# The end of the last feed-forward part in another order, and the first one's expert sums on two other engines

## What was changed

In the first feed-forward part ScalarE multiplies each expert's output by its gate into a buffer (`weighted`, in the space of U), and GpSimd adds the four parts together and to X. In the last part, the first batch's hidden products, its gate rows and half of its spread gates move into the last attention slots, on other PSUM banks (`H1_BANKS`). Its outputs come between the second batch's projection and transposes. The second batch's hidden products, shared expert, gate rows and spread gates follow one another; its outputs go chunk by chunk into four banks, beginning with the tail, and are added and stored in two halves. Each batch has a tail buffer of its own.

```diff
+H1_BANKS = (3, 4, 7, 0)
-START_HIDDEN1 = (CROSS1_START + 4 * ITEMS, 0)
+START_HIDDEN1 = (CROSS1_START + 4 * ITEMS - 5, 0)
...
-            for b in range(B):
-                sp.wait_ge(x_final, b + 1)
-                sp.dma_start(out_v[b], X[:, tiles(b), :]).then_inc(written, 16)
+            sp.wait_ge(x_final, 1)
+            sp.dma_start(out_v[0], X[:, tiles(0), :]).then_inc(written, 16)
+            for t in (0, 2):
+                sp.wait_ge(x_final, 2 + t // 2)
+                sp.dma_start(out_v[1][:, t:t + 2, :], X[:, TB + t:TB + t + 2, :]).then_inc(written, 16)
... GpSimd
+                pool.wait_ge(base_ready, b + 1)
+                for t in range(TB):
+                    k = TB * b + t
+                    w, xt = weighted[t % 2], X[:, k, KEEP:D]
+                    pool.wait_ge(y_used, k + 1)
+                    nc.gpsimd.tensor_tensor(w[:, 0:2 * OC], w[:, 0:2 * OC], w[:, 2 * OC:4 * OC], ALU.add).then_inc(y_halved, 1)
+                    pool.wait_ge(y_halved, k + 1)
+                    for i in range(2):
+                        nc.gpsimd.tensor_tensor(xt, xt, w[:, OC * i:OC * i + OC], ALU.add).then_inc(y_added, 1)
+                        pool.wait_ge(y_added, 2 * k + i + 1)
... ScalarE
+            def outputs(b, t):
+                k = TB * b + t
...
+                if k >= 2:
+                    act.wait_ge(y_added, 2 * (k - 1))
+                act.wait_ge(y_mm, k + 1)
+                for e in range(E0):
+                    last = nc.scalar.activation(weighted[t % 2][:, OC * e:OC * e + OC], bank(OUT_BANKS[t % 2], P, OC, OC * e),
+                                                ACT.Identity, scale=G[:, b, 5, t, e:e + 1])
+                last.then_inc(y_used, 1)
...
+            def first_ffn1():
+                for _ in range(5):
+                    yield
+                gelu_table()
+                hidden1(0, 0)
+                hidden1(0, 1)
+                yield
+                hidden1(0, 2)
+                gate_rows(0)
+                yield
+                hidden1(0, 3)
+                yield
...
             gate_work = ffn1_in(1)
-            hidden1(0, 0)
             next(gate_work)
-            for c in range(1, 4):
-                hidden1(0, c)
-            run_ffn1(gate_work, shared=shared, hidden=hidden1, gate_rows=gate_rows)
+            shared(0)
+            for _ in range(6):
+                next(gate_work)
+            for c in range(4):
+                hidden1(1, c)
+            shared(1)
+            gate_rows(1)
... TensorE
+            def first_ffn1():
+                for c in range(3):
+                    hidden1(0, c)
+                    yield
+                yield
+                yield
+                hidden1(0, 3)
+                yield
+                gate_rows(0)
+                yield
+                spread(0, (0, 1))
+                yield
...
+                if b == 0:
+                    for t in range(TB):
+                        from_tail(t, start=True, stop=False)
+                        for c in range(4):
+                            if t == 0:
+                                pe.wait_ge(h1_gated, c + 1)
+                            last = from_hidden(t, c, start=False, stop=c == 3)
+                else:
+                    pe.wait_ge(gT_ready, b + 1)
+                    pe.wait_ge(x_final, 1)
+                    for t in range(TB):
+                        from_tail(t, start=True, stop=False)
                     for c in range(4):
+                        pe.wait_ge(h1_gated, 4 * b + c + 1)
+                        for t in range(TB):
+                            last = from_hidden(t, c, start=False, stop=c == 3)
+                last.then_inc(y1_mm, 1)
...
             gate_work = ffn1_in(1)
             next(gate_work)
-            run_all(after)
-            run_ffn1(gate_work, shared=shared, hidden=hidden1, gate_rows=gate_rows, spread=spread, outputs=outputs1)
+            spread(0, (2, 3))
+            shared(0)
+            next(gate_work)
+            outputs1(0)
+            for _ in range(4):
+                next(gate_work)
+            for c in range(4):
+                hidden1(1, c)
+            shared(1)
+            gate_rows(1)
+            spread(1, range(4))
+            outputs1(1)
... VectorE
             def prep_cross1(b):
-                dve.wait_ge(y_used, TB * (b + 1))
+                dve.wait_ge(y_added, 2 * TB * (b + 1))
...
-            def outputs(b, t):
-                ...
-                for e in range(E0):
-                    ins = nc.vector.scalar_tensor_tensor(out=xt, in0=bank(OUT_BANKS[t % 2], P, OC, OC * e),
-                                                         scalar=G[:, b, 5, t, e:e + 1], in1=xt,
-                                                         op0=ALU.mult, op1=ALU.add)
...
+                    for t in (0, 2):
+                        two = slice(TB * b + t, TB * b + t + 2)
+                        nc.vector.tensor_tensor(X[:, two, :], X[:, two, :], PS[:, LAST_BANKS[t]:LAST_BANKS[t] + 2, 0:D], ALU.add)\
+                            .then_inc(x_final, 1)
...
+            def first_ffn1():
+                for _ in range(6):
+                    yield
+                gate_rows(0)
+                yield
+                spread(0, (0, 1))
+                yield
...
             next(gate_work)
-            run_ffn1(gate_work, gate_rows=gate_rows, spread=spread, finish=finish)
+            spread(0, (2, 3))
+            run_all(gate_work)
+            finish(0)
+            gate_rows(1)
+            spread(1, range(4))
+            finish(1)
```

More of the change, by code:

```diff
@@ L301, in tiles @@
             return slice(TB * b, TB * b + TB)
+        tails = (tail[:, :], sq[:, 0, :])
+        weighted = [U[:, TB * i:TB * i + TB, :].rearrange("p t d -> p (t d)")[:, 0:E0 * OC] for i in range(2)]
         ident = C("ident")
@@ L343, in build @@
         h_mm, h_act, h_times = sem("h_mm"), sem("h_act"), sem("h_times")
-        y_mm, y_used = sem("y_mm"), sem("y_used")
+        y_mm, y_used, y_halved, y_added = sem("y_mm"), sem("y_used"), sem("y_halved"), sem("y_added")
+        gates0 = sem("gates0")
         h1_mm, h1_act, h1_gated = sem("h1_mm"), sem("h1_act"), sem("h1_gated")
@@ L467, in build, with tile_out @@
         GATE_STAGES, QUERY_STAGES = (5, 8), (4, 7, 9, 10)
[L469 to L491, removed]
-            for c in range(1, 4):
[L493 to L503, removed]
+        TAIL_BANK, GT_BANK = 5, 1
+        LAST_BANKS = (1, 2, 5, 6)
+        def tile_out(b, t):
+            return bank(LAST_BANKS[t], P, D) if b else bank(TAIL_BANK, P, D, D * t)
+        FILL_K0, FILL_QA0, FILL_QA1, FILL_K1, FILL_KS0, FILL_KS1, FILL_W_TAIL, FILL_TAIL, FILL_VS, FILL_ALL, FILL_TAIL1, FILL_TAIL1_ONE = range(1, 13)
         PIECES = 8
@@ L585, in _ @@
             out_v = out.rearrange("b (t p) d -> b p t d", p=P)
-            for b in range(B):
-                sp.wait_ge(x_final, b + 1)
-                sp.dma_start(out_v[b], X[:, tiles(b), :]).then_inc(written, 16)
-            sp.wait_ge(written, 16 * B)
+            sp.wait_ge(x_final, 1)
[3 more added lines that the diff above has]
+                sp.dma_start(out_v[1][:, t:t + 2, :], X[:, TB + t:TB + t + 2, :]).then_inc(written, 16)
+            sp.wait_ge(written, 16 * 3)
         @block.gpsimd
@@ L672, in _ @@
             for b in range(B):
+                pool.wait_ge(base_ready, b + 1)
[8 more added lines that the diff above has]
+                        pool.wait_ge(y_added, 2 * k + i + 1)
                 for half in range(2):
                     stack_dmas(pool, SP_Q1 + b, half, range(3), True)
+            pool.wait_ge(f32_ready, SP_SELF + 2 * B)
+            fill(tails[1][64:P, :], 0.0)
+            pool.wait_ge(pool_fills, fills[0])
+            fill(tails[1][96:97, :], 1.0)
         @block.scalar
@@ L907, in hidden @@
                 nc.scalar.activation(HB[:, dst, :], bank(H_BANKS[(b * N_HIDDEN + k) % 4]), func).then_inc(h_act, 1)
+            def outputs(b, t):
+                k = TB * b + t
+                if t == 0:
+                    act.wait_ge(gates0, b + 1)
+                if k == 0:
+                    act.wait_ge(rowsT_mm[T_FFN0], B)
+                if k >= 2:
[5 more added lines that the diff above has]
+                last.then_inc(y_used, 1)
             def hidden1(b, c):
@@ L912, in hidden1 @@
                 act.wait_ge(h1_mm, 4 * b + c + 1)
-                nc.scalar.activation(HB[:, 4 * b + c, :], bank(H_BANKS[c]), ACT.Gelu, bias=V(f"b1_{c}")).then_inc(h1_act, 1)
+                nc.scalar.activation(HB[:, 4 * b + c, :], bank(H1_BANKS[c]), ACT.Gelu, bias=V(f"b1_{c}")).then_inc(h1_act, 1)
             def shared(b):
@@ L919, in shared @@
                 act.wait_ge(tail_mm, b + 1)
-                if b:
-                    act.wait_ge(y1_mm, b)
-                nc.scalar.activation(tail[0:HE, :], bank(TAIL_BANK, HE), ACT.Gelu, bias=bs1_c[:, 0:1]).then_inc(tail_ready, 1)
```

(92 more changed lines are left out.)

## The computation

```python
x = x + xattn0(layernorm(x), ctx)
h = layernorm(x); h = h + self_attention(rms(h)) ; f = rms(h)      # first 32 columns left alone
wts = top2(softmax(f @ gate_w.T))                                  # 4 experts
x = x + h + wts[:,0:1]*o0 + wts[:,1:2]*o1 + wts[:,2:3]*o2 + wts[:,3:4]*o3   # columns 32..127
x = x + xattn1(layernorm(x), ctx)
y = layernorm(x)
gate = top2(sigmoid(y @ gate_W))                                   # 8 experts of 64
h = gelu(einsum('bsd,edh->bseh', y, W1) + b1)
x = x + sum_e gate_e * (h_e @ W2_e + b2_e) + gelu(y @ Ws1 + bs1) @ Ws2 + bs2
```

## Baseline

| | |
|---|---|
| median of 3 runs | 382.3 us (381.01 to 382.32) |
| profiled execution | 380.51 us, span 378.7 us |
| TensorE busy | 319.9 us (84%) |
| VectorE busy | 227.0 us (60%) |
| ScalarE busy | 187.4 us (49%) |
| GpSimd busy | 76.7 us (20%) |
| chain that ended last | PE 57%, DVE 18%, ACT 10%, DMA 8%, issue 5% |

### Profiler output for the unedited kernel

The page is one execution under the profiler, slowest core; times in us unless marked ns, Lnnn a source line. Parts: engine busy times, 40 slices in busy tenths (PEclk is TensorE's granted clock), DMA queues, the critical chain, the costliest instruction groups (busy, mean ns, idle before and its releaser), DMA issues.

```text
span 378.7 us, 6090 instructions
## 1 busy us (share of the span) xinstructions
PE 319.9 (84%) x2172; PEld 170.6 (45%) x2172; DVE 227.0 (60%) x722; ACT 187.4 (49%) x391; POOL 76.7 (20%) x135
## 2 busy tenths in 40 slices
PE   3687999898658699998798879998968798898895
PEld 1465545443224445454453234564654344433754
DVE  5968776735495977776854031164396777754641
ACT  3243545586016756665557456347404565558230
POOL 7895000009800591000100010000600600000000
PEclk9859999999858999999989989999995999999599
DMA  7492310005400270000000000000400400000000
GB/s 218 132 311 70 93 33 18 4 1 141 113 0 1 76 179 3 3 3 1 3 0 5 0 2 0 0 2 0 125 4 1 126 4 2 4 1 0 2 28 28
DMA packets 15519, 16.44 MB, mean 43 GB/s; under 512 B 5365, under 2 KB 13346, under 8 KB 15490
## 3 DMA queue, kind: packets, MB, share of 16 engines
q1 hardware_dynamic: 9946, 10.05, 8.7%
q0 software_dynamic: 4320, 5.72, 6.3%
q10 hardware_dynamic: 1224, 0.30, 0.3%
HBM read 4.78 MB, written 0.52 MB: 14 GB/s over the span
## 4 chain that ended last, share of the span: by engine, by line
PE 57%; DVE 18%; ACT 10%; DMA 8%; issue 5%; ACTq 0%; SPq 0%; DVEq 0%
PE PS L1082 7%; PE PS L1018 7%; DMA QA<-nrows 6%; DVE nmax L1397 5%; PE PS L1214 4%; PE PS L1046 4%; PE PS L1210 3%; PE PS L1071 3%; PE PS L1286 3%; PE PS L1232 2%; PE PS L977 2%; PE PS L1093 2%; PE PS L1242 2%; PE PS L1051 2%; ACT PR L763 2%
## 5 line engine op out<-in xcount | busy, mean ns | idle before, releaser
L1397 DVE TENSOR_REDUCE nmax<-PS 128x2 f32<-128x308 f32 (+4 forms) x256 | 113.0, 479 | 51.5 <-PE PS L1022 28.8
L763 ACT ACTIVATE PR<-PS 128x512 f32<-128x512 f32 x208 | 96.1, 498 | 56.2 <-PE PS L1047 27.9
L1018 PE MATMUL PS<-KS,QA 96*128 96x154 bf16 (+4 forms) x256 | 64.9, 285 | 12.4 <-DVE nmax L1397 7.5
L425 POOL DMA_DIRECT2D QA<-parts x58 | 32.7, 570 | 137.8 <-ACT parts L735 135.3
L1018 PEld LDWEIGHTS PS<-KS,QA 96*128 96x128 bf16 x256 | 26.2, 103 | 48.1 <-DVE nmax L1397 28.7
L1046 PE MATMUL PS<-QA,KS 128*128 128x512 bf16 (+3 forms) x128 | 38.1, 304 | 7.8 <-ACT PR L763 5.7
L1022 PE MATMUL PS<-causal_b,ident_b 128*128 128x128 bf16 x128 | 29.7, 233 | 0.0
L1047 PE MATMUL PS<-causal_tb,ident_b 128*128 128x128 bf16 x128 | 27.9, 220 | 0.0
L907 ACT ACTIVATE PR<-PS 128x512 f32<-128x512 f32 x26 | 15.0, 598 | 19.3 <-PE PS L1210 9.7
L1082 PE MATMUL PS<-PR,VS 128*9 128x512 f32 (+3 forms) x256 | 23.7, 443 | 0.9 <-ACT O L749 0.9
L1020 PE MATMUL PS<-msk,ident_b 128*128 128x154 bf16 x128 | 24.1, 243 | 0.0
(11 more groups left out here) (190 smaller groups left out, 537.6 us busy)
## 6 DMA issues: line engine op xcount, KB each, us to landing
QA<-parts POOLq DMA_DIRECT2D x58, 64.0 KB, 2.9
QA<-parts SPq DMA_DIRECT2D x50, 64.0 KB
wl<-in_late SPq DMA_DIRECT2D x4, 665.5 KB, 6.9
KS<-parts POOLq DMA_DIRECT2D x24, 64.0 KB, 3.0
KS<-parts SPq DMA_DIRECT2D x12, 64.0 KB
cst<-in_consts SPq DMA_DIRECT2D x1, 552.0 KB, 5.4
X<-in_x SPq DMA_DIRECT2D x2, 256.0 KB, 4.4
out_x<-X SPq DMA_DIRECT2D x2, 256.0 KB, 2.3
```

The costliest lines, as they stand in the source:

```text
L425: e.dma_start(dst(at), src(part)).then_inc((stacked_by_pool if pool_side else stacked)[half][k], 16)
L763: nc.scalar.activation(PRv[0:rows, N % 2, head, at:at + S - q0], bank(T_BANKS[tj % 2], rows, S - q0, q0), ACT.Exp).then_inc(probs, 1)
L1018: last = mm(bank(bk, P, w, w * i), q, keys, start=True, stop=layer == CROSS1)
L1397: nc.vector.tensor_reduce(nmax[:, N % 2, at:at + len(ts)], PS[:, S_BANKS[sj % 3], 0:w * len(ts)].rearrange("p (t k) -> p t k", k=w), AX.X, ...
```

## A guess before measuring

It took chains that cross engines, not one engine's busy time, as the bound in both places. The front gives about nothing; the end 4 + 1 - 10 = -5, so 377.2 us, range 373.5 to 381.

## On the chip

The edit saved 1.1% of the run time.

The changed kernel took 377.23 us (median of 4 runs, 374.83 to 379.5); the kernel before took 381.8 us beside it (4 runs). The ratio is 0.9891, interval 0.9847 to 0.9934: faster by 1.1%, by this ratio about 4.2 us (the two medians differ by 4.6). The profiled execution took 376.24 us with a span of 374.2 us, against 378.7 us.

A forecast was written before the change was run, and what follows sets the result against it.

The forecast's parts named there:

- outputs by chunk: Second batch's outputs at the end: VectorE waited 4.43 us, 20 products behind the last gated chunk; by chunk four left: -3.4 us.
- Products in the last attention slots and the gate copy ahead of O: End of attention: three hidden products cost about 2.5 us, ScalarE's gate-row copy ahead of O's last copy about 1.5: +4.
- Table load out of the way: Last part: ScalarE's 1.28 us table load and earlier copies no longer stand between the statistics and their root: -1.7 us.
- First outputs ahead of the transposes: Last part: the first batch's outputs now come ahead of the second batch's transposes, costing another +1 us.
- the way to 384 us: Strongest other way: TensorE's clock falls in the reordered end, first outputs delay transposes, front losses stay; slower got 0.07.
- Gates taken at once: Last part: gates ready at 361.05 were taken by TensorE at 362.96, behind the first outputs; removing this gives -1.9 us.
- Hidden products in the gate time: Last part: the second batch's hidden products fill the time in which VectorE works out its gates: about -2.7 us.
- by chunk only four are left: Second batch's outputs: only four products, not 20, would remain behind the last gated chunk; basis of the -3.4 us.
- Storing in halves: End of the kernel: storing the second batch's outputs in two halves gains 0.3 us.
- The first feed-forward part: First batch's statistics some 1 us later, about 1 us back in the second batch from VectorE's relief: together about nothing.

## Looking back

### Why the prediction was right

I forecast 377.2 us, 5 us below the kernel before, as a sum of +4 for work that moves ahead of the end of attention, +1 for the first batch's outputs ahead of the second batch's transposes, -10 for what is gained behind them, and nothing from the first feed-forward part. Measured: 377.23 us, ratio 0.9891, about 4.2 us. That the median met the forecast to a tenth of a microsecond is luck: executions of the changed kernel took 374.83 to 379.5 us, the outputs by chunk gave 1.7 us less than forecast, and a gain of about 1 us in front and a clock that differed between the two traces stood in no term.

**The main cause** is that the second batch's hidden products and its shared expert now run while VectorE works out that batch's gates, and not behind them. From the gate transposes to the end it took 15.74 us before and 10.34 after. With only these products put back behind the gates, TensorE stood still for 5.42 us in the trace, and the time went to 383.82 us, ratio 1.0024: the whole gain was gone. Of the 6.8 us that this stretch grew by there, 4.0 are the order and 2.8 a clock of 0.50 behind the standstill. The new tail alone, with the first part's sums as before, had a ratio of 0.9898.

**Products in the last attention slots and the gate copy ahead of O, forecast +4.** Right: the last product of probabilities and values came 2.3 us later, the copy of O another 1.3 us, and the second batch's projection was 4.26 us late in all. The last 0.65 us were not in the sum: the first batch's product of the shared expert now stands ahead of the projection.

**Table load out of the way, forecast -1.7.** Right: the normalisation came 1.71 us closer. The 1.28 us load now lies in ScalarE's wait for the statistics.

**First outputs ahead of the transposes, forecast +1.** The transposes wait 0.5 us for them. Not in the sum was the clock: the old order granted 0.57 from 350 to 362 us, the new one 1.00 from 344 to 372 in its first trace, and from the transposes to the gate logits it took 1.54 us less. This is no gain of the new order: in four of six traces with the new tail the clock fell there too, and the transposes came 1.5 to 3.2 us later than in the first. I had named a falling clock as the way to 384 us, but not that the kernel before already paid for one. One execution of the changed kernel went that way, 383.66 us with 0.77 granted from 345 to 360 us and 0.79 behind.

**Gates taken at once, forecast -1.9.** Right: 1.85 us. TensorE now begins 0.06 us after VectorE.

**Hidden products in the gate time, forecast -2.7, and outputs by chunk, forecast -3.4.** The sum was nearly right, its parts were not. From the gate transposes to the last gated chunk 7.89 us became 4.40: -3.5. From the last gated chunk to VectorE's sums 4.43 became 2.76: -1.7. The failed step is "by chunk only four are left". TensorE begins the outputs at 366.3 us, the chunks are all gated at 368.26, and the 20 products took 4.7 us without a gap, so over half of them were still to come. TensorE has no gap there and binds the end. With the outputs by tile again, from the gate transposes to the end it took 2.8 us more, an estimated 0.9 of it from the order and 1.9 from a clock that fell to 0.64; it fell there in one execution with the outputs by chunk as well.

**Storing in halves, forecast -0.3.** About right: from the start of VectorE's last sums to the end 3.42 us became 3.18.

**The first feed-forward part, forecast nothing.** With the sums alone on ScalarE and GpSimd the kernel had a ratio of 0.9974 (0.9948 to 1.0001), about 1 us faster. GpSimd's additions took 1.44 us a tile, not the 1.0 of the forecast. Still the loss was 0.3 us, not 1: the statistics came 1.4 us later, but most of that lay in TensorE's other work. The gain was 1.1 to 1.9 us, because VectorE's freed 1.38 us a tile bring the next maxima forward: they are transposed 10.4 us after the second batch's first output product, before 11.3. The Trainium skill, "GPSIMD Engine Reference", section 4.1 (Engine selection), puts GpSimd at about half of VectorE's speed for two inputs. The trace has 1.27 us for a two-input sum of 512 columns on GpSimd and 0.69 us for one on VectorE: it agrees.

**Where the rest went.** In the changed kernel's first trace the tail, from the last attention item but one to the end, gave 5.7 us and the front, from the first output product of the first feed-forward part to that point, 1.3 us: 7 in all. The unchanged work ahead of both ended 2.5 us later there than in the trace before, which leaves the 4.5 us between the two spans; over the executions its end varied by 3.3 us (241.98 to 245.32 us). The tail varied with the clock. The first trace had 1.00 throughout; in the run of the new tail alone it fell to 0.69 between 352 and 356 us, and the tail gave 1.6 us less; in an execution of the changed kernel at 0.77 and 0.79 the tail took 48.3 us, no less than the 47.7 before. What every trace with the products ahead of the gates and the clock at 1.00 behind them has is the stretch of 10.3 us from the gate transposes to the end, against 15.7 in both traces of the old order. From the start of the tail to the gate transposes the new order stood between 0.3 us ahead and 2.9 us behind the kernel before.

### What to carry to other kernels

When one engine works out a short chain (here 5.3 us of small gate operations on VectorE), put ahead of its consumer everything on the waiting engine that doesn't need the result. The order within the work that follows was worth far less here: an estimated 0.9 us against 4. Count what an engine still has to do when the last input arrives, by its own durations, before giving a reordering credit for hiding it. Compare stretches between fixed points of two traces, with the granted clock beside them: the untouched front of this kernel moved by almost as much as the change gained.

### What the hardware showed

The same instructions in the same order did not always get the same clock. In the tail of the changed order, one trace was granted 1.00 from 344 to 372 us; another, with only the earlier sums different, 0.69 between 352 and 356 us; and the changed kernel itself, in another execution, 0.77 from 345 to 360 us. The longest pause of TensorE between 340 us and these falls was 1.3 us, and the first trace has the same pause without a fall. Products that fill TensorE's pauses gave 376.62 us against 377.23 and 377.6 without them, too little to say that pauses decide it. The Trainium skill, "TensorE: Matmul & The Clock Gate", section "What's actually happening", says of the start of a kernel that the number of slow products varies between runs of one and the same kernel. Here the level differed between executions far behind the start, and no run shows what decides it.

A 128x16 operation on VectorE that takes 0.17 us took 0.45 us when it began 0.2 us into a GpSimd sum of 0.63 us; both ended within 0.03 us of each other. All six traces with the GpSimd sums have one such operation: in four it is this one, and in two (pauses filled, outputs by tile) the one ahead of it, which began together with a GpSimd sum of 0.59 us and took 0.61 us. The Trainium skill, "GPSIMD Engine Reference", section 1 (Specifications), says that GpSimd's way to SBUF is shared with VectorE and that instructions with two SBUF inputs contend; this operation reads a buffer of SBUF twice, and agrees. It cost 0.28 us, once in an execution, and 0.44 us in those two.
